# Ranking graph edges on one core: source order by block, drains for an engine's own results, destination rows two batches late

**Profiler page.** One profiled execution on the slowest core, in us unless ns is written; L12 is line 12 of the kernel. 1 busy time (PEld: TensorE's weight loads), 2 busy tenths in 40 slices (PEclk: granted clock), 3 DMA queues, 4 the chain that ended last, 5 costly groups with the idle time before them and its releaser, 6 DMA issues. The chain is left out here.

```text
span 11031.8 us, 113673 instructions
## 1 busy us (share of the span) xinstructions
PE 6610.4 (60%) x25911; PEld 3868.4 (35%) x25911; DVE 6037.9 (55%) x19329; ACT 2960.0 (27%) x9449; POOL 5783.6 (52%) x6086
## 2 busy tenths in 40 slices
PE   3444444545884555565666777774555568856665
PEld 2433333433443333433334111133333334433332
DVE  8554544443003766644444999965555579953333
ACT  0000000101873222200001777761222226600000
POOL 2566656665003666566661878851555530036665
PEclk8666666656997676756666999986666669965655
DMA  3111111111555333333332555541666656623333
GB/s 99 43 44 47 40 46 49 45 41 39 175 174 159 93 93 93 75 100 91 92 91 68 171 170 170 167 111 57 190 187 188 184 135 176 176 73 92 92 92 82
DMA packets 790811, 1188.79 MB, mean 108 GB/s; under 512 B 162030, under 2 KB 633524, under 8 KB 777230
## 3 DMA queue, kind: packets, MB, share of 16 engines
q0 software_dynamic: 246400, 552.44, 19.4%
q1 hardware_dynamic: 543757, 629.10, 17.6%
HBM read 923.59 MB, written 257.40 MB: 107 GB/s over the span
## 5 line engine op out<-in xcount | busy, mean ns | idle before, releaser
L1071 POOL DMA_INDIRECT ring<-scaled_table,idx_s x832 | 788.4, 948 | 1175.1 <-DVEq L188 775.0
L951 POOL DMA_INDIRECT big<-x_table,rec_d_sb x808 | 813.9, 1007 | 1089.1 <-DMA x_table<-big 725.3
L1652 POOL DMA_INDIRECT ring<-att_table,rec_d_sb x808 | 776.8, 961 | 837.0 <-DVE acc L1764 302.2
L1323 PE MATMUL bank<-ring,wts 128*128 128x512 f32 x1664 | 939.7, 650 | 388.9 <-issue 173.2
L307 POOL DMA_INDIRECT rec_s<-acc,big x784 | 792.2, 1010 | 701.8 <-DVE big L532 452.9
L1997 PE MATMUL bank<-ring 128*128 128x256 f32 x1664 | 800.1, 629 | 411.9 <-DVE ring L1979 233.0
L1245 POOL DMA_INDIRECT ring<-y_table,idx_s x832 | 816.0, 981 | 410.0 <-DVEq L188 193.1
L307 POOL DMA_INDIRECT rec_d<-x_res,big x784 | 798.5, 1018 | 432.0 <-issue 254.4
L1071 POOL DMA_INDIRECT ring<-h_table,rec_d_sb x808 | 765.2, 947 | 463.1 <-issue 164.0
L1098 PE MATMUL bank<-ring 128*128 128x256 f32 x1616 | 711.0, 569 | 469.4 <-issue 447.6
L1033 PE MATMUL bank<-big,ring 128*128 128x256 f32 x1616 | 613.9, 555 | 612.6 <-issue 481.3
(11 more groups left out here) (316 smaller groups left out, 13769.0 us busy)
## 6 DMA issues: line engine op xcount, KB each, us to landing
weights_dram<-acc SPq DMA_DIRECT2D x104, 1024.0 KB, 4.5
ring<-weights_dram SPq DMA_DIRECT2D x832, 128.0 KB
rows_spill<-ring SPq DMA_DIRECT2D x808, 128.0 KB
big<-rows_spill SPq DMA_DIRECT2D x808, 128.0 KB, 2.2
ring<-key_dram SPq DMA_DIRECT2D x98, 1024.0 KB
big<-dl_dram SPq DMA_DIRECT2D x50, 512.0 KB
ring<-y_table,idx_s POOLq DMA_INDIRECT x832
ring<-scaled_table,idx_s POOLq DMA_INDIRECT x832
```

The lines of the kernel that those rows point to most:

```text
L951: g.indirect_dma_start(out=xg[:, c % RG, :], out_offset=None, in_=x_table, in_offset=bass.IndirectOffsetOnAxis(ap=recd3i[:, c, D_IDX:D_IDX ...
L1071: g.indirect_dma_start(out=slot[:, c % ring_len, :], out_offset=None, in_=table, in_offset=bass.IndirectOffsetOnAxis(ap=index(c), axis=0)) ...
L1323: pe.matmul(ps[6 + u % 2], oh1[c // 4 % 2][:, c % 4, :], mid[:, c % 2, 0:512], start=(c % GS == 0), stop=(c % GS == GS - 1)).then_inc(summ ...
L1652: g.indirect_dma_start(out=ag[:, n % R3, :], out_offset=None, in_=att_table, in_offset=bass.IndirectOffsetOnAxis(ap=recd3i[:, n, D_IDX:D_I ...
```

**Old kernel.**

| what | value |
|---|---|
| median of 3 runs | 11021.03 us (10983.47 to 11043.5) |
| the profiled execution, its span | 11033.66 us, 11031.8 us |
| TensorE matmuls busy | 6610.4 us (60%) |
| TensorE weight loads busy | 3868.4 us (35%) |
| VectorE busy | 6037.9 us (55%) |
| ScalarE busy | 2960.0 us (27%) |
| GpSimd busy | 5783.6 us (52%) |
| the same in 6100 to 7200 us | VectorE 997.83, ScalarE 865.55, GpSimd 883.49 us |

**Task.**

```python
# layer 0, twice:  msg = xt[src] * norm;              agg = segment_sum(msg, dst)
#   norm = w * rsqrt(segment_sum(w, src)[src] * segment_sum(w, dst)[dst] + EPS)
# layer 1: w = silu(silu(edge_attr_8 @ fc_w1) @ fc_w2) @ fc_w3   # the edge network
#          ns, nv = segment_sum(products of w, ys[dst], edge_attr_4, src)
# layer 2: attention; alpha from h[src], h[dst], edge_attr_3; softmax over the edges of one dst
# layer 3: msg = segment_sum(scaled[dst], src);  out = (msg + scaled) * dinv
# after each: x = layernorm(x + layer(x))
```

**Patch.** The source order is only ranked by block, not by node: a one-hot of the block for 16 columns at once, one product with ones and one with a triangle for each batch, and a running sum on VectorE give the places. The degrees by node of both ends are then counted, with the weights' three bf16 parts and a one as four-fold columns of the count's product. The destination order is still ranked by node; its picks come after the next batch's running sums, and its rows two batches behind their one-hots. GpSimd waits only for what it scatters next. Waits of VectorE and ScalarE for their own last result are drains.

```diff
         def then_v(ins):
-            ins.then_inc(v_step.s, 1)
-            v_step.over(1)
-            v.wait_ge(v_step.s, v_step.n(0))
+
+            v.drain()
 
         def then_a(ins):
-            ins.then_inc(a_step.s, 1)
-            a_step.over(1)
-            a.wait_ge(a_step.s, a_step.n(0))
+
+            a.drain()
...
             g.wait_ge(prefilled.s, 32)
-            g.wait_ge(attrs_staged.s, 4 * QUARTERS)
-            g.wait_ge(fields_staged.s, 1)
             for k, (stage, table, landed) in enumerate(((stage_s, rec_s_dram, scattered_s),
                                                         (stage_d, rec_d_dram, scattered_d))):
+                g.wait_ge(fields_staged.s, k + 1)
                 for j in range(EJ):
+                    if k == 0 and j % EH == 0:
+                        g.wait_ge(attrs_staged.s, 4 * (j // EH + 1))
                     if j % BJ == 0:
                         g.wait_ge(rows_ready.s, k * NBATCH + j // BJ + 1)
                     g.indirect_dma_start(
...
+        def blocks_tensor():
+
+            for b in range(NBATCH):
+                pe.wait_ge(blocks_hot.s, b + 1)
+                pe.matmul(ps[0][:, 0:BJ * NB], ones_b, hot_b[b % 2],
+                          start=(b == 0), stop=(b == NBATCH - 1)).then_inc(blocks_counted.s, 1)
+
+        def places_tensor(b):
+
+            pe.wait_ge(blocks_hot.s, NBATCH + b + 1)
+            if b >= 2:
+                pe.wait_ge(rows_ready.s, b - 1)
+            pe.matmul(ps[2 + b % 2][:, 0:BJ * NB], ones_b, hot_b[b % 2], start=True, stop=True)
+            pe.matmul(ps[4 + 3 * (b % 2)][:, 0:BJ * NB], at_or_behind, hot_b[b % 2],
+                      start=True, stop=True).then_inc(blocks_summed.s, 1)
 
         def count_tensor(k, b):
 
             at_b = k * NBATCH + b
             pe.wait_ge(counted_hot.s, at_b + 1)
             for q in range(BJ):
-                ins = pe.matmul(ps[0][:, k * NB:(k + 1) * NB], cnt_lo[at_b % 2][:, q, :], cnt_hi[at_b % 2][:, q, :],
+                ins = pe.matmul(counts[k], cnt_lo[at_b % 2][:, q, :],
+                                cnt_w[at_b % 2][:, q].rearrange("p s k -> p (s k)"),
                                 start=(b == 0 and q == 0), stop=(b == NBATCH - 1 and q == BJ - 1))
             ins.then_inc(counted_used.s, 1)
 
-        def start_tensor(k):
-            pe.wait_ge(totals.s, k + 1)
...
+            bank = ps[2 + b % 2]
             pe.matmul(bank[:, 0:nk * NB].rearrange("p (j k) -> p j k", j=nk), ident, rows(carry, nk, NB),
                       start=True, stop=False)
             for q in range(BJ):
                 ins = pe.matmul(bank[:, (q + 1) * NB:nk * NB].rearrange("p (j k) -> p j k", j=BJ - q),
-                                hot_lo[at_b % 2][:, q, :], rows(hot_hi[at_b % 2][:, q, :], BJ - q, NB),
+                                hot_lo[b % 2][:, q, :], rows(hot_hi[b % 4][:, q, :], BJ - q, NB),
                                 start=False, stop=(q == BJ - 1))
             ins.then_inc(prefix_done.s, 1)
-            for q in range(BJ):
-                pe.matmul(ps[6][:, k * P:k * P + 3 * NB], hot_lo[at_b % 2][:, q, :],
-                          hot_w[at_b % 2][:, q].rearrange("p s k -> p (s k)"),
-                          start=(b == 0 and q == 0), stop=(b == NBATCH - 1 and q == BJ - 1))
-
...
+        def pick_tensor(b):
+
+            pe.wait_ge(prefix_kept.s, b + 1)
+            pe.wait_ge(rows_ready.s, NBATCH + max(0, b - 1))
             for half in range(2):
-                pe.wait_ge(lanes_hot.s, 2 * at_b + half + 1)
+                pe.wait_ge(lanes_hot.s, 2 * b + half + 1)
                 for q in range(half * HT, (half + 1) * HT):
-                    ins = pe.matmul(ps[4][:, q * NB:(q + 1) * NB], lane_hot[half][:, q - half * HT, :],
-                                    snap[at_b % 2][:, q, :], start=True, stop=True)
+                    ins = pe.matmul(pick_bank[b % 2][:, q * NB:(q + 1) * NB], lane_hot[half][:, q - half * HT, :],
+                                    snap[b % 2][:, q, :], start=True, stop=True)
                 ins.then_inc(picks_done.s, 1)
 
         def prepare_tensor():
+            pe.wait_ge(consts.s, 2)
+            blocks_tensor()
+            pe.wait_ge(keys_ready.s, 1)
+            for q in range(7):
+                width = min(P, EJ - q * P)
+                ins = pe.transpose(key_bank[q // 4][0:width, (q % 4) * P:(q % 4 + 1) * P],
+                                   key_f[:, q * P:q * P + width], ident)
+            ins.then_inc(key_turned.s, 1)
+            for b in range(NBATCH):
+                places_tensor(b)
+            pe.wait_ge(key_kept.s, 1)
             for k in range(2):
-                pe.wait_ge(keys_ready.s, k + 1)
...
-            start_tensor(0)
-            pe.wait_ge(key_kept.s, 2)
-            for b in range(NBATCH):
-                rank_tensor(0, b)
-                count_tensor(1, b)
-                pick_tensor(0, b)
-            start_tensor(1)
-            for b in range(NBATCH):
-                rank_tensor(1, b)
-                pick_tensor(1, b)
+                for b in range(NBATCH):
+                    count_tensor(k, b)
+            start_tensor()
+            pe.wait_ge(rows_ready.s, NBATCH)
+            for b in range(NBATCH + 1):
+                if b < NBATCH:
+                    rank_tensor(b)
+                if b >= 1:
...
+        def blocks_vector(b, pass_i):
+            at_b = pass_i * NBATCH + b
+            if pass_i == 0:
+                if b >= 2:
+                    v.wait_ge(blocks_counted.s, b - 1)
+            elif b >= 2:
+                v.wait_ge(blocks_summed.s, b - 1)
+            v.tensor_tensor(hot_b[b % 2].rearrange("p (k j) -> p k j", k=NB), lanes(iota_p[:, 0:NB], NB, BJ),
+                            rows(key_hi[0][:, b * BJ:(b + 1) * BJ], NB, BJ), ALU.is_equal).then_inc(blocks_hot.s, 1)
+
+        def block_starts_vector():
+            v.wait_ge(blocks_counted.s, NBATCH)
+            then_v(v.tensor_reduce(units, ps[0][:, 0:BJ * NB].rearrange("p (k j) -> p k j", k=NB), AX.X, ALU.add))
+            unit_starts(GS * P, units, ends_s)
+            then_v(v.tensor_scalar(base, firsts, float(GS * P), None, ALU.mult))
+
+        def block_places_vector(b):
+
+            js = slice(b * BJ, (b + 1) * BJ)
+            v.wait_ge(blocks_summed.s, b + 1)
+            then_v(v.tensor_tensor_scan(behind, restart, ps[2 + b % 2][:, 0:BJ * NB], 0.0, ALU.mult, ALU.add))
+            then_v(v.tensor_tensor(behind3, behind3, lanes(base, NB, BJ), ALU.add))
+            v.tensor_copy(base, behind3[:, :, BJ - 1])
+            then_v(v.tensor_tensor(sums, behind, ps[4 + 3 * (b % 2)][:, 0:BJ * NB], ALU.add))
+            then_v(v.tensor_tensor(sums, sums, hot_b[b % 2], ALU.mult))
+            then_v(v.tensor_reduce(place, sums.rearrange("p (k j) -> p j k", k=NB), AX.X, ALU.add))
+            table_rows(0, js, b, NCS)
 
         def count_vector(k, b):
             js, at_b = slice(b * BJ, (b + 1) * BJ), k * NBATCH + b
             if at_b >= 2:
                 v.wait_ge(counted_used.s, at_b - 1)
             v.tensor_tensor(cnt_lo[at_b % 2], rows(iota_p, BJ, P), lanes(key_lo[k][:, js], BJ, P), ALU.is_equal)
-            v.tensor_tensor(cnt_hi[at_b % 2], rows(iota_p[:, 0:NB], BJ, NB), lanes(key_hi[k][:, js], BJ, NB),
-                            ALU.is_equal).then_inc(counted_hot.s, 1)
-
-        def start_vector(k, unit, ends):
-
-            v.wait_ge(counted_used.s, (k + 1) * NBATCH)
-            if k:
-                v.wait_ge(prefix_done.s, NBATCH)
-            then_v(v.tensor_copy(nodes, ps[0][:, k * NB:(k + 1) * NB]))
-            v.drain().then_inc(totals.s, 1)
-            v.wait_ge(offsets_in.s, k + 1)
-            then_v(v.tensor_scalar(units_i, ps[0][:, 5 * NB:6 * NB], float(unit - 1), None, ALU.add))
+            then_v(v.tensor_tensor(hot_hi[at_b % 2], rows(iota_p[:, 0:NB], BJ, NB), lanes(key_hi[k][:, js], BJ, NB),
+                                   ALU.is_equal))
+            v.tensor_tensor(cnt_w[at_b % 2], hot_hi[at_b % 2].rearrange("p j (o k) -> p j o k", o=1)
+                            .to_broadcast([P, BJ, 4, NB]),
+                            w_part[:, :, js].rearrange("p s (j o) -> p j s o", o=1).to_broadcast([P, BJ, 4, NB]),
+                            ALU.mult).then_inc(counted_hot.s, 1)
+
...
+        def rank_vector(b):
+            js = slice(b * BJ, (b + 1) * BJ)
+            if b >= 2:
+                v.wait_ge(prefix_done.s, prefix_done.n(b - 1))
+            v.tensor_tensor(hot_lo[b % 2], rows(iota_p, BJ, P), lanes(key_lo[1][:, js], BJ, P), ALU.is_equal)
+            v.tensor_tensor(hot_hi[b % 4], rows(iota_p[:, 0:NB], BJ, NB), lanes(key_hi[1][:, js], BJ, NB),
+                            ALU.is_equal).then_inc(ranked_hot.s, 1)
+            v.wait_ge(bcast_in.s(b, 2), bcast_in.n(b, 2))
             for q in range(BJ):
...
+        def rows_vector(b):
+            v.drain()
+            v.wait_ge(picks_done.s, 2 * b + 2)
```

(115 more changed lines are left out.)

206 lines of the change are left out of this document (84 added, 122 removed).

**Effect.** Change in run time: +2.2%.

The changed kernel takes 11,268.2 us (median of 10 runs, 11,221.4 to 11,303.0) against 11,016.8 us before (10 runs): a ratio of 1.0224, 95% interval 1.0202 to 1.0246. It is 2.2% slower, some 250 us. The span of the profiled execution was 11,266.8 us, with a mean granted TensorE clock of 0.765 against 0.718 before, so a lower clock is not what makes it slower.

The account below looks back on a forecast made before the run. The preparation's path was taken to be VectorE's: source places, counts, destination ranks, the last at TensorE's pace. Starting the edge network 880 us earlier, with drains costing 30 us, gave 11,021 - 880 + 30 = 10,170 us, range 9,980 to 10,390 us.

Parts of the forecast that it names:

- VectorE's end of the preparation: Destination ranks on VectorE, after source places and counts: start near 885 us, take 930 us, end near 1,815 us.
- GpSimd's scatters are not the floor of this part: Preparation: scatters need 1,041 and 1,053 us without waits on VectorE, ending near 2,280 us while the edge network runs.
- 880 us less: Preparation before the edge network: start moves from near 2,730 us to near 1,840 us, later stages keeping their lengths.
- The pace of the destination ranks: Destination ranking in the preparation: TensorE sets the pace, 19 us per batch against some 24.4 us before, 930 us in all.
- The free parts: Source places at about 6 us a batch, ending near 390 us; then counts of both ends, 470 us for 98 batches.
- The edge network's start: TensorE's edge network waits for VectorE's last act of preparation, not for the scatters; it starts near 1,840 us.
- Drains in place of waits that were already met: Third stage (416) and attention (up to four a chunk): perhaps 0.1 us each from forbidden overlap, 30 us back.
- The strongest rival named: Several thousand drains cost some 0.3 us each where VectorE is full, about 11,200 us; chance of slower 0.03.

Follow-up runs that it names:

- run 242: Not a follow-up run: in "first run 242 us shorter", the scatters by source, from first to last 1312.4 us before and 1070.1 us in the changed kernel.

**Why the prediction was wrong.**

It said 10,170 us, 850 us faster; the measured change is 2.2% slower, some 250 us. Of the 1,098 us between forecast and measurement, VectorE's end of the preparation accounts for most: it was put near 1,815 us and came at 2,821.0 us.

**The step that failed** is "GpSimd's scatters are not the floor of this part": that the scatters run beside the ranking and cost only their own time. They do not. From about the 17th scatter of an unbroken run on, TensorE's and VectorE's work is seen by those who wait for it only at about one instruction every 1.40 us. A count batch of 32 TensorE instructions took 44.8 us beside scatters and 4.58 us without; a place batch of 13 VectorE instructions took 18.2 us and 5.5 us. So the ranking moves mainly while GpSimd pauses and beside the first scatters after a pause. GpSimd's scatters with their gaps took 2,069 us of the changed preparation (busy time and "issue" in its groups), and 2,094 us before; the rest, in which GpSimd had not begun or waited, grew from some 633 to some 780 us.

**What the old order had that the new one lost.** Before, rows for GpSimd became ready in pairs of batches, so it paused for 10.6 to 12.6 us after 32 scatters, time and again (idle before 238.06, 290.75 and 345.33 us in its timeline). VectorE was busy for 20.73 of 21 us beside the first 16 scatters of such a run and for 3.44 of 21 us beside the next 17; each pause gave it a fresh start, and the counts of the destination order slipped into the ranks of the source order. The change takes the ranks of the source order away, lets GpSimd start 132 us earlier and makes its first run 242 us shorter. But that run has no pause above 3.0 us, so the counts, now of both ends and with weights, stand nearly alone behind it: 480 us in which no scatter is issued. Together with 22 us more in the destination scatters this is 122 us more preparation, in place of the 880 us less that were forecast. This is the main cause, and four runs show it. Without the source scatters, the first destination scatter started at 818.9 us, not at 1,602.2 us. With the same scatters put behind the counts, all work done, the kernel took 5.6% more than before, as the destination ranks stood still in turn. With the weights left out of the counts the hole fell from 480.0 to 301.7 us. And with GpSimd waiting for each scatter to land, 2.4 to 3.3 us apart, all the ranking was done at 1,297 us beside the scatters. (That kernel took 11,454.6 us all the same, 3.8% more than before, as its spaced scatters alone took 2,046.0 us.)

The same step had the edge network run beside the last scatters. With the source scatters spaced, it ran beside the unbroken ones by destination, and TensorE issued 245 products in 700 us, against 1,256 in 300 us when it runs alone. So even with a ranking that ended early, a part of the forecast gain would have been lost.

**The pace of the destination ranks** was forecast at 19 us a batch from TensorE's products and loads, 238 of 300 us. That was wrong in itself: the two are counted apart and overlap, so their sum is no pace. Beside spaced scatters the batches took 10.2 us each; in the changed kernel they took 25.4 us, nearly the 25.0 us of before, in runs of scatters and pauses. The 12.5 us that VectorE waited per batch for picks looked like TensorE's pace and was not. The picks of one batch and VectorE's next step, in the kernel before and in the changed one:

```profile
284.16 3.83 PE L441 MATMUL bank<-big,wts 128*128 128x25 f32 x18 [0.50 <-issue]
288.10 0.57 DVE L517 TENSOR_TENSOR ring<-big,bank 128x400 f32<-128x400 bf16 x1 [25.15 <-PE bank L441]
```

```profile
1859.23 4.57 PE L452 MATMUL bank<-big,wts 128*128 128x25 f32 x32
1879.08 0.57 DVE L563 TENSOR_TENSOR ring<-big,bank 128x400 f32<-128x400 bf16 x1 [16.04 <-remote]
```

Before, the first 14 of the 32 picks needed from 261.6 to 283.7 us, beside scatters that ended at 280.1 us, and the last 18 took 3.83 us behind them. In the changed kernel all 32 were done at 1,863.8 us, and VectorE went on 15.3 us later, when the run of scatters beside it had ended.

**The free parts were sized well.** Places 6 us a batch, measured 5.5 to 6.0 us without scatters; counts 4.8 us a batch, measured 4.58 us. In the changed kernel they were done at 929 and 1,572 us, against some 330 and 790 us undisturbed. The edge network's start follows VectorE's end, as forecast, 18 us behind it; that end came 1,006 us later than forecast. (The 880 us of the forecast are 10 us less than from 2,730 to 1,840 us, which decides nothing.)

**Drains in place of waits that were already met** were put at 30 us, by 0.1 us each. The mechanism was right and the size too small. The third stage, where VectorE is nearly full, grew by 80 us; the drain ahead of its sums left 108.8 us of idle time there against 25.2 us with the wait put back, 0.21 us each. The attention grew only by 3.6 us, from 1,325.7 to 1,329.3 us, but it had also got a third product buffer. With all drains turned back to semaphores, and the new order and that buffer kept, its gathers took 1,310.3 us against 1,320.2 us with drains, and the kernel was still 1.4% slower than before. By the totals drains account for about a third of the loss (0.8 of 2.2%), and not for the preparation, whose first run of scatters was the same within 1 us.

The strongest rival named, drains at 0.3 us in every full stage, some 11,200 us, came near the right total from the wrong place: 122 of the 235 us between the two profiled executions are in the preparation, and the forecast gain there never came.

The Trainium skill, SBUF — State Buffer, section "SBUF: two separate sides", says that on the engines' side only VectorE and GpSimd can block each other, by an exclusive port pair, and that TensorE and ScalarE never wait for it. That rule would put the cost on the instructions of VectorE and GpSimd alone. Here the trace does not agree with it as the cause: the products of TensorE are the ones reported 83 us late, and VectorE's instructions themselves keep their durations (2.29 us for the one-hot beside scatters, 2.28 us without). The same page's warning, that a VectorE instruction can hold GpSimd's descriptors up, fits a smaller thing: single scatters stretch to 2.44 us while VectorE runs its bf16 product.

Perfetto Trace Analysis in the Trainium skill, section "DMA Instruction — SWDGE (GPSIMD)", says that a software DMA's row ends when its descriptors are written, and the landing is not in it. The trace agrees: rows of 0.95 us, and 1.40 us more until the landing released GpSimd in the spaced run.

What carries the reports, and why an unbroken run of scatters delays them while scatters 2.4 us apart do not, stays open; no run took that apart. A backlog of transfers it is not: the core's DMA engines moved nothing from 1,125 us on, and VectorE waited until 1,150.6 us. The delay goes by instructions, also by those that signal nothing: a count batch took 32 x 1.40 us, and only its last product signals. All the traces are of executions in which every instruction was recorded, and no run shows whether the recording has a part in the delay. Nor was it tried how long and how frequent pauses must be; those of 3.0 us after every 113 scatters were not enough, and those of 10.6 to 12.6 us after 32 gave the others a fresh start.

**What to carry to other kernels.**

Before giving work to the time "beside" a long run of scatters issued by GpSimd, look in the trace for how the other engines progress there: count instructions per scatter, and compare one batch's duration inside and outside the run. A wait whose releaser had finished long before is not that engine's pace, and busy times that overlap must not be added to make one. And do not put a drain in place of a wait on an older result that is already met: the wait cost next to nothing, and the drain 0.21 us each where VectorE was nearly full. Even in place of waits for the last result it brought nothing: undisturbed, a place batch took 5.5 us with drains and 5.1 to 5.4 us with semaphores.

**What the runs showed that was not expected.**

- After some 17 indirect scatters without a break (1.26 us apart), finished work of TensorE and VectorE is seen at about one instruction every 1.40 us, by drain or by semaphore. GpSimd's own step mostly stays at 1.26 us and is 1.40 us only at times. With scatters 2.4 to 3.3 us apart nothing of this is seen.
- It outlasts the run: the last scatter started at 1,122.2 us, and the count batch that waited for finished products started at 1,150.6 us.
- The data are not late: in the spaced run the landing released the next scatter 2.4 us after the start of the last, and behind the unbroken run the DMA engines were idle from 1,125 us.
- TensorE's granted clock was 1.00 (the upper level, 2.4 GHz) in the counts, where it was busy for a third of the time, and on average 0.58 in the destination ranks, between the upper level and 1.2 GHz; with the ranks undisturbed and TensorE 92% busy it was 0.76. The higher clock of the changed kernel saved nothing that shows in the total.
